# A three-gate attention kernel: TensorE's second phase written out, and three steps of its order moved

**Profiler page.** The page is one execution under the profiler, slowest core; times in us unless marked ns, Lnnn a source line. Parts: engine busy times, 40 slices in busy tenths (PEclk is TensorE's granted clock), DMA queues, the critical chain, the costliest instruction groups (busy, mean ns, idle before and its releaser), DMA issues.

```text
span 2748.7 us, 55718 instructions
## 1 busy us (share of the span) xinstructions
PE 1909.1 (69%) x18900; PEld 1266.6 (46%) x18900; DVE 2614.1 (95%) x1887; ACT 2016.3 (73%) x2495; POOL 2186.1 (80%) x1207
## 2 busy tenths in 40 slices
PE   4665466456645777778777787777767777777774
PEld 4665466456645544434444444433434444444431
DVE  7999999999998999999999999999999999999997
ACT  5788778878877577777777777777777777777774
POOL 8999999999997576776767767677676776767767
PEclk8788778778876677766767667676776667766665
DMA  9999989989991089898988999898898998988985
GB/s 336 410 373 333 317 301 330 331 305 312 333 322 44 16 302 302 298 304 304 307 297 298 306 304 309 289 303 296 306 303 296 306 302 299 314 292 298 307 284 213
DMA packets 250052, 811.11 MB, mean 295 GB/s; under 512 B 47866, under 2 KB 53284, under 8 KB 249892
## 3 DMA queue, kind: packets, MB, share of 16 engines
q1 hardware_dynamic: 246488, 802.33, 84.4%
q10 hardware_dynamic: 3404, 6.30, 0.6%
HBM read 532.19 MB, written 276.34 MB: 294 GB/s over the span
## 4 chain that ended last, share of the span: by engine, by line
POOL 44%; issue 29%; DVE 13%; PE 9%; ACT 2%; POOLq 1%; DMA 1%; DVEq 0%; ACTq 0%; SPq 0%
POOL image L468 23%; POOL scaled L428 15%; DVE scaled L794 5%; PE conv_ps L899 4%; POOL cmax_b L432 3%; DVE cmax_b L777 3%; DVE wmax L767 2%; PE csum_ps L890 1%; DVE normed L712 1%; PE gates_ps L1007 1%; PE turn_ps L828 1%; DVE gates_ps L692 1%; POOL z_h L444 1%; PE csum_ps L828 1%; POOL gate_ws L459 1%
## 5 line engine op out<-in xcount | busy, mean ns | idle before, releaser
L468 POOL TENSOR_TENSOR image<-image,scaled 128x1024 f32<-128x1024 f32 x499 | 1177.4, 2362 | 453.4 <-DVE scaled L794 453.2
L613 ACT ACTIVATE scaled<-image,small 128x1024 f32<-128x1024 f32 x502 | 622.4, 1240 | 378.9 <-POOL image L468 378.6
L794 DVE TENSOR_TENSOR scaled<-gates_ps,scaled 128x1024 f32<-128x1024 f32 x502 | 603.3, 1202 | 76.6 <-PE gates_ps L828 36.9
L559 ACT ACTIVATE normed<-image,small 128x1024 f32<-128x1024 f32 x512 | 628.9, 1231 | 25.9 <-DVE cmax_b L777 15.3
L518 ACT ACTIVATE normed<-image,small 128x1024 f32<-128x1024 f32 x512 | 589.2, 1151 | 77.5 <-issue 16.6
L428 POOL TENSOR_TENSOR scaled<-image 128x1024 f32<-128x1024 f32 x256 | 604.2, 2371 | 8.1 <-DVE wmax L705 4.3
L692 DVE SCALAR_TENSOR_TENSOR gates_ps<-image,small,gates_ps 128x1024 f32<-128x1024 f32 x480 | 592.8, 1280 | 0.0
L777 DVE TRANSPOSE_TENSOR_REDUCE cmax_b<-normed 128x64 f32<-128x2048 f32 x256 | 588.8, 2300 | 0.0
L767 DVE TENSOR_REDUCE wmax<-normed 128x16 f32<-128x2048 f32 x256 | 580.1, 2266 | 5.4 <-ACT normed L559 5.3
L890 PE MATMUL csum_ps<-normed,mean_strip 128*32 128x128 f32 x8192 | 445.3, 353 | 125.4 <-ACT normed L559 100.7
L1007 PE MATMUL gates_ps<-pix,gw_stack 54*128 54x512 bf16 (+2 forms) x1024 | 429.4, 505 | 119.0 <-DVE scaled L794 91.5
(11 more groups left out here) (100 smaller groups left out, 1315.2 us busy)
## 6 DMA issues: line engine op xcount, KB each, us to landing
image<-in_x SPq DMA_DIRECT2D x256, 1024.0 KB, 7.5
out<-image SPq DMA_DIRECT2D x512, 512.0 KB, 4.2
image<-in_x SPq DMA_DIRECT2D x480, 512.0 KB, 5.0
kept_pools<-pools ACTq DMA_DIRECT2D x16, 384.0 KB, 2.3
pools<-kept_pools SPq DMA_DIRECT2D x16, 384.0 KB, 4.6
pix<-via_s SPq DMA_DIRECT2D x240, 12.0 KB
bands<-via_lines SPq DMA_DIRECT2D x1, 2688.0 KB, 12.8
via_s<-ws_parts SPq DMA_DIRECT2D x64, 24.0 KB, 4.0
```

What stands on the lines that cost most here:

```text
L468: pool.tensor_tensor(image[:, r, f, :], image[:, r, f, :], scaled_unit(s, last), ALU.add).then_inc(added, 1)
L559: act.activation(normed[:, k % 2, f, :], image[:, k, f, :], ACT.Identity, scale=col(A, f), bias=col(D, f)).then_inc(normed_ready, 1)
L613: act.activation(scaled_unit(s, last), image[:, r, f, :], ACT.Identity, scale=col(A3, f), bias=col(D3, f)).then_inc(scaled_ready, 1)
L794: dve.tensor_tensor(unit_px, gates_ps[:, f, :], unit_px, ALU.mult).then_inc(gated, 1)
```

**Starting point.**

- time, median of 3: 2752.39 us
- profiled execution, time: 2750.43 us
- its span: 2748.7 us
- VectorE (DVE) busy: 2614.1 us, 95%
- GpSimd (POOL) busy: 2186.1 us, 80%
- ScalarE (ACT) busy: 2016.3 us, 73%
- TensorE (PE) busy: 1909.1 us, 69%
- mean granted TensorE clock: 0.718 of full
- DMA: 811.11 MB, mean 295 GB/s

**Task.**

```python
def _zpool(z): return jnp.stack([z.max(axis=1), z.mean(axis=1)], axis=1)
def _conv7(z, w, b):      # 7x7, padding 3, two channels in, one out
    ...
def _gate(z, w, b): return jax.nn.sigmoid(_conv7(_zpool(z), w, b))
# x: (16, 256, 128, 128) f32, axes N, C, H, W
mean = x.mean(axis=(0, 2, 3), keepdims=True)
var = x.var(axis=(0, 2, 3), keepdims=True)
x_norm = (x - mean) * jax.lax.rsqrt(var + EPS)
x_norm = x_norm * bn_w.reshape(1, -1, 1, 1) + bn_b.reshape(1, -1, 1, 1)
x1 = jnp.transpose(x_norm, (0, 2, 1, 3))
o1 = jnp.transpose(_gate(x1, wH, bH) * x1, (0, 2, 1, 3))
x2 = jnp.transpose(x_norm, (0, 3, 2, 1))
o2 = jnp.transpose(_gate(x2, wW, bW) * x2, (0, 3, 2, 1))
o3 = _gate(x_norm, wS, bS) * x_norm
out = (o1 + o2 + o3) / 3.0
return x + gamma * out
```

**Modification.** TensorE's loop over images 1 to 14 is written out, with an image number that is a constant. On TensorE the maximum taps of the pixel gate (`conv_s_max`) come first in their step, ahead of the row matmuls of `spread` and of the channel sums (`csum_unit`), which in those steps follow `spread`. In `spread` the transposes of the column gate, for both units of the first tile, come ahead of the waits for the stacked gates and the pixel rows, and they open the accumulation group in place of the matmul. On ScalarE the sigmoids move one step later and from behind `scale` to ahead of it, and the three parts of the stacking go to three steps (6, 7 and 8 after the turn, where all were in step 6). The pixel gate leaves for DRAM after 4 steps in place of 5, and the rows of the next image's first group are fetched after 5 in place of 6 steps in the upper half.

```diff
--- before.py
+++ after.py
@@ -71,8 +71,9 @@
              for n, taps in ((3, range(TAPS, 11)), (2, range(11, 2 * TAPS)))}
     W_MAX, S_MEAN, S_MAX = after_turn(1), after_turn(2), after_turn(3)
     TURNED, C_TURNED = after_turn(1), after_turn(2)
-    SPLIT_AT, SIGMOID, PICK_AT, STACK = after_turn(3), after_turn(4), after_turn(4), after_turn(6)
-    LEAVE_S, FIRST_S = after_turn(5), {t + 6 + part: part for t, part in TURN.items()}
+    SPLIT_AT, SIGMOID, PICK_AT = after_turn(3), after_turn(5), after_turn(4)
+    STACK, STACK_OLD, STACK_NEW = after_turn(6), after_turn(7), after_turn(8)
+    LEAVE_S, FIRST_S = after_turn(4), {t + (7 if part == LOW else 5): part for t, part in TURN.items()}
     S_ROWS = {4 * g - 4: g for g in range(1, GROUPS) if g != GROUPS // 2}
     S_ROWS.update({step: 0 if part == UP else GROUPS // 2 for step, part in FIRST_S.items()})
     assert all(s >= 4 * g - 4 for s, g in S_ROWS.items() if g)
@@ -80,7 +81,7 @@
     H_CONV = {13 + n: range(2 * n, 2 * n + 2) for n in range(TAPS)}
     H_SIGMOID = max(H_CONV) + 1
     FILL = UNITS - LEAD
-    assert max(SIGMOID) < UNITS - 3 and min(POOLS) > min(S_MAX) and min(EARLY) > max(SIGMOID) - UNITS
+    assert max(STACK_NEW) < UNITS and min(POOLS) > min(S_MAX) and min(EARLY) > max(SIGMOID) - UNITS
 
 
     TAIL = 12
@@ -587,7 +588,7 @@
                 act.activation(stack[0:OLD, :, groups], picked_ps[0:OLD, :, groups], ACT.Identity,
                                bias=col(ONES)[0:OLD]).then_inc(w_stacked, 1)
 
-            def stack_rest(m, part):
+            def stack_old(part):
 
                 g = part * PICKS
                 old = min(PICKS, GROUPS - 1 - g)
@@ -595,7 +596,6 @@
                 picked_ps = turn_ps[:, :, :].rearrange("p f (i c) -> p f i c", i=PICKS)
                 act.activation(stack[OLD:KBOTH, :, g + 1:g + 1 + old], picked_ps[OLD:KBOTH, :, 0:old], ACT.Identity
                                ).then_inc(w_stacked, 1)
-                stack_new(part, slice(2, PICKS))
 
             def scale(j, r, f, first=False, last=False):
 
@@ -641,16 +641,18 @@
                         normalise(m, k, f, fill or (first and s + LEAD < UNITS))
                     if goes(TURNED, s, fill, last):
                         csum_leaves(gate_image(j, TURNED[s]), TURNED[s], fill)
+                    if goes(SIGMOID, s, fill, last):
+                        sigmoids(gate_image(j, SIGMOID[s]), SIGMOID[s], fill)
                     if goes(STACK, s, fill, last):
                         stack_first(gate_image(j, STACK[s]), STACK[s], fill or (first and STACK[s] == LOW))
                     if not fill:
                         scale(j, s // HALVES, s % HALVES, first, last)
                     if goes(TURNED, s, fill, last):
                         take_pools(gate_image(j, TURNED[s]), TURNED[s], fill)
-                    if goes(SIGMOID, s, fill, last):
-                        sigmoids(gate_image(j, SIGMOID[s]), SIGMOID[s], fill)
-                    if goes(STACK, s, fill, last):
-                        stack_rest(gate_image(j, STACK[s]), STACK[s])
+                    if goes(STACK_OLD, s, fill, last):
+                        stack_old(STACK_OLD[s])
+                    if goes(STACK_NEW, s, fill, last):
+                        stack_new(STACK_NEW[s], slice(2, PICKS))
                     if s == H_SIGMOID and not last:
                         sigmoid_h(j + 1, fill)
 
@@ -990,26 +992,26 @@
             def spread(j, r, f, first=False):
 
                 g = r // GTILES
-                if r == 0 and f == 0:
-                    pe.wait_ge(h_sigmoid, j + 1)
+                if not (first and r == 0):
+                    pe.wait_ge(gated, unit(j, r, f) - 1)
+                if r == 0:
+                    if f == 0:
+                        pe.wait_ge(h_sigmoid, j + 1)
+                    for row in range(ROWS):
+                        turn(gates_ps[:, f, row * W:(row + 1) * W], gate_h[:, f * P:(f + 1) * P],
+                             start=row % QROWS == 0, stop=False)
                 if r in (0, TOP) and f == 0:
                     pe.wait_ge(w_stacked, STACKS * half_count(j, r // TOP) + 1)
                 if r in (GTILES, TOP + GTILES) and f == 0:
                     pe.wait_ge(w_stacked, STACKS * (half_count(j, r // TOP) + 1))
                 if r % GTILES == 0 and f == 0:
                     pe.wait_ge(s_rows[g % 2], 2 * 16 * (j * (GROUPS // 2) + g // 2 + 1))
-                if not (first and r == 0):
-                    pe.wait_ge(gated, unit(j, r, f) - 1)
                 rows = KROWS if r == 0 else KSAME if r % GTILES else KBOTH
                 for q in range(QUADS):
                     px = (r % GTILES) * TPX + q * QPX
-                    dst = gates_ps[:, f, q * QPX:(q + 1) * QPX]
-                    last = pe.matmul(dst, gw_stack[0:rows, g, f * P:(f + 1) * P], pix[0:rows, g % 2, px:px + QPX],
-                                     start=(r == 0), stop=(r == TILES - 1), skip_group_check=True)
-                    if r == 0:
-                        for row in range(QROWS):
-                            last = turn(dst[:, row * W:(row + 1) * W], gate_h[:, f * P:(f + 1) * P],
-                                        start=False, stop=False)
+                    last = pe.matmul(gates_ps[:, f, q * QPX:(q + 1) * QPX], gw_stack[0:rows, g, f * P:(f + 1) * P],
+                                     pix[0:rows, g % 2, px:px + QPX], start=False, stop=(r == TILES - 1),
+                                     skip_group_check=True)
                 last.then_inc(gates_ready, 1)
 
             pe.wait_ge(picker, PICKERS)
@@ -1018,7 +1020,10 @@
                 for s in range(FILL if fill else 0, UNITS):
                     m, k, f = pooled_unit(j, s)
                     pooling = not (last and s + LEAD >= UNITS)
-                    if pooling:
+                    s_first = goes(S_MAX, s, fill, last)
+                    if s_first:
+                        conv_s_max(gate_image(j, S_MAX[s]), S_MAX[s])
+                    if pooling and not s_first:
                         csum_unit(m, k, f, fill)
 
                     if s + 1 < UNITS and not fill:
@@ -1027,6 +1032,8 @@
                         if fill:
                             pe.wait_ge(consts, CONSTS)
                         spread(j + 1, 0, 0, fill)
+                    if pooling and s_first:
+                        csum_unit(m, k, f, fill)
                     if s in EARLY and not (last and EARLY[s][0] == UP):
                         part, taps = EARLY[s]
                         conv_w_mean(gate_image(j, part), part, taps)
@@ -1038,8 +1045,6 @@
                         conv_w_max(gate_image(j, W_MAX[s]), W_MAX[s])
                     if goes(S_MEAN, s, fill, last):
                         conv_s_mean(gate_image(j, S_MEAN[s]), S_MEAN[s])
-                    if goes(S_MAX, s, fill, last):
-                        conv_s_max(gate_image(j, S_MAX[s]), S_MAX[s])
                     if goes(PICK_AT, s, fill, last):
                         pick_gates(gate_image(j, PICK_AT[s]), PICK_AT[s])
                     if s in H_CONV and not last:
@@ -1047,7 +1052,7 @@
 
             steps(-1, fill=True)
             steps(0, first=True)
-            with pe.Fori(1, N - 1) as j:
+            for j in range(1, N - 1):
                 steps(j)
             steps(N - 1, last=True)
```

**Predicted.** VectorE was taken to set the pace, with 76 us of gaps to win from; 30 us at the image change plus 18 us behind ScalarE's scale gave 48 us, about 2705 us; with 3 us added, 2708 us, range 2694 to 2733.

**After the run.** Run time went down by 2.5%.

| | before | after |
|---|---|---|
| time, median | 2752.1 us | 2680.2 us |
| ratio after/before | | 0.9745, 95% interval 0.9726 to 0.9765 |
| span of the profiled execution | 2748.7 us | 2679.0 us |
| VectorE busy | 2614.1 us, 95% | 2605.8 us, 97% |
| GpSimd, ScalarE busy | 2186.1, 2016.3 us | 2188.2, 2024.9 us |

What follows compares the result with a forecast made beforehand.

Steps and rivals of the forecast that it cites:

- That VectorE binds and its gaps are what can be won: Second phase: VectorE takes about 113 us an image, idle 4 to 5 us; only these gaps, 76 us in all, can be won.
- 0.3 to 0.6 us an image: Wait left at unit 1 after the image change; about 30 of the 36.9 us behind the column gates come back.
- a wait of 1.05 us as the one at unit 1 without a jump: Image change: VectorE waits 2.77 us after the loop's jump back, 1.05 us where the loop is entered without a jump.
- 18 of 31.0 us as winnable: Gate stages: taps first, later sigmoids and spread stacking win about 18 us behind ScalarE's scale; the last image lacks this cause.
- 3 us were added for new waits: Allowance for small new waits: picking comes later and TensorE's next row matmuls stand close behind it.
- Written out, TensorE loses the 2.00 us of the jump; the transposes ahead take what is left: Image change: writing out removes TensorE's 2.00 us without issue; unit 0's transposes ahead of the rows' wait absorb the remaining late start.
- The gate stages: Twice an image ScalarE waits 3.98 us for maximum taps, its scale is late, and VectorE waits 1.09 us; most goes.
- The way to the slower side: Later split and picking make row matmuls miss VectorE by 2 us net, 28 times: about 2810 us; over 2% slower, chance 0.04.

**Why the prediction was wrong.**

**The main cause of the outcome.** In the second phase VectorE sets the pace, and the change closed nearly all of its gaps: the waits of its gate multiply fell from 76.1 to 14.4 us, 61.7 of the 69.7 us by which the span became shorter. Two places carried them. At the image change TensorE came late with the gates of unit 1; writing out the loop alone took the kernel from 2748 to 2729 us, and with the column gates ahead of the rows' wait as well to 2707 us. At the stages that build the gates ScalarE waited for TensorE's maximum taps with a scale behind them, and did its three stackings in one step; the new order there, with the earlier fetch of the pixel rows, gave the other 27 us, to 2680 us. Two kernels that differ in nothing but this order took 2710.41 and 2681.95 us.

**That VectorE binds and its gaps are what can be won: right in the main.** After the change VectorE is busy 97% of the span, and its work did not change. But 8.3 us of the gain lie outside the gaps, in its recorded busy time (2614.1 to 2605.8 us).

**The direction: right; the size: too small.** 44 us were forecast and 72 measured, so 2708 us missed 2680 us, and the range ended at 2694. The step that failed is the sizing of what is left of each gap. It set about 31 of the 76 us as staying or coming back, where 14 stayed. These 17 us and the 8.3 us of busy time are nearly all of the 28 us by which it missed.

- At the image change the prediction left 0.3 to 0.6 us an image, 7 of 36.9 us. Nothing was left: with the change in, TensorE is ready 1.3 us ahead of VectorE. The prediction also read a wait of 1.05 us as the one at unit 1 without a jump. It stands at unit 0 of image 1 (start 1067.83); unit 1 follows at 1071.16 without a wait.
- Behind ScalarE's scale it took 18 of 31.0 us as winnable, because part of the waits lie in the last image. The right idea was given a size without adding up the rows. Five waits at the end of the trace before, from 0.39 to 2.83 us, make 7.35 us, so 23.6 us were winnable, and 23.5 went (31.0 to 7.5).
- 3 us were added for new waits, because splitting and picking come later. They did not come: the waits behind the row matmuls fell from 8.2 to 6.9 us.
- A closed gap is worth more than the idle time shown. A gate multiply that comes behind a gap begins after the end of the instruction ahead of it; without a gap it begins about 0.08 us before that end (in the kernel after one begins at 1504.66, where the reduction ahead of it runs from 1502.47 for 2.27 us, to 1504.74). There were 69 such gaps before and 19 after, and 50 times 0.08 us are 4 us, as an estimate. It fits half of the 8.3 us by which VectorE's busy time fell; another 3.1 us lie in VectorE's seven additions of the last image, which took 19.2 us before and 16.1 after.

**"Written out, TensorE loses the 2.00 us of the jump; the transposes ahead take what is left": right in this order, and half of the story.** Written out alone, VectorE's wait at the image change fell from about 2.7 to 0.76 us, and with the column gates ahead it was gone. But the same was had without moving them: the whole change with the old order of `spread` took 2681.95 us. What moved in their place is the fetch of the pixel rows, one step earlier, which the prediction did not name. Written out with that fetch alone the kernel took 2710.41 us; without the fetch and without the column gates' place, all else as in the change, 2695.88 us. The two are substitutes, because both take TensorE's wait for the rows (1.37 us in the trace of the kernel that is only written out) off the way to unit 1.

**The loop's share depends on how far TensorE is ahead at the jump.** Writing the loop out gave 19 us in the kernel before and about 10 us when it was the last thing to be done. In the kernel before TensorE is late even without the jump, by the 0.76 us that stay when the loop alone is written out, and its whole pause reaches VectorE: 2.00 and 0.76 us make 2.76, and 2.77 were measured. With everything changed but the loop TensorE has a lead of 1.3 us at unit 1, and of a pause of 1.56 us only 0.26 reach VectorE. The column gates' place in turn gave 10 us with the loop kept and 23 us with it written out: with the loop kept the pauses at the 13 jumps grew from 25.3 to 46.4 us in sum. So no single share can be named for a part; what else is there decides it.

**The gate stages: right in mechanism, with less detail than the rows give.** The prediction said that ScalarE waits for the maximum taps, that its scale is late, and that this costs VectorE twice an image. The two waits of an image both lie where the upper half's gates are built, and have two causes: at unit 28, behind the sigmoids, 15.1 us in all before the change, and at unit 30, behind the stackings, 0.57 us in each of 15 images, 8.6 in all:

```profile
1510.15 1.02 ACT L596 ACTIVATE gw_stack<-turn_ps 48x1024 bf16<-48x1024 f32 x1
1511.20 0.68 ACT L587 ACTIVATE gw_stack<-turn_ps,small 64x512 bf16<-64x512 f32 x1
...
1512.91 1.23 ACT L613 ACTIVATE scaled<-image,small 128x1024 f32<-128x1024 f32 x1
...
1514.25 1.23 DVE L794 TENSOR_TENSOR scaled<-gates_ps,scaled 128x1024 f32<-128x1024 f32 x1 [0.57 <-ACT scaled L613]
```

Both are gone after the change. ScalarE's wait for the taps fell from 3.98 to 1.37 us. With the taps alone put back in their old place the kernel took 2698.41 us, 18 us more, and the waits behind the scale rose from 7.5 to 21.6 us; the wait at unit 30 stayed away there, so it is not the taps' place that closed it.

**The way to the slower side** (split and picking a step later make the row matmuls late) did not come, as the fall of the waits behind the row matmuls shows.

What stays open: why the waits behind ScalarE fell by 9 us when only the column gates were moved in the written-out kernel (in every second image the wait at unit 28 is missing); no run separates it. The later sigmoids and the spread stacking were not put back one by one, so their shares stay open too.

**What to carry to other kernels.**

Where one engine sets the pace, list its waits by releaser, add up for each the rows that the change can't reach (first and last passes), and take the rest as gone if the releaser comes out ahead of the engine that waits; trimming each term for safety cost this prediction its range. How much of a pause reaches the engine that sets the pace is the pause less the lead of the engine that pauses, so measure the lead first. Ask of every hidden latency what else would hide it: two parts that remove the same wait are worth one, and a part that is worth 23 us beside one neighbour can be worth nothing beside another. In such a change even a line that seems housekeeping, here a fetch one step earlier, belongs in the sum.

**What the runs showed of the hardware.**

The jump back of TensorE's loop, whose body holds some 900 matmuls, leaves TensorE idle each time, and not for the same time: at the 13 jumps of the kernel before for 1.43 to 3.25 us (25.3 in all), with the column gates ahead and the loop kept for 3.16 to 5.05 us (46.4), with everything changed but the loop for 1.05 to 3.31 us (22.7). At all 39 jumps the normalised unit that TensorE takes next was ready before it stopped, also where a row names that unit's engine as what ended the wait. At the same place in the written-out kernels it has no idle time. The page's row of the instruction queue differs with it; in the kernel with the loop and in the kernel after, in this order:

```profile
q8 instruction: 144, 2.36, 0.3%
```

```profile
q8 instruction: 120, 1.97, 0.3%
```

The 24 packets more, 16.4 KB each (2.36 MB by 144), stand against 13 jumps, close to two a jump; all three kernels of this study with the loop have 144 packets, all seven written out have 120. The Trainium skill, "Runtime: NRT & Kernel Launch", section "Instruction fetch mechanics", says that a taken branch whose target is not in the engine's window of two instruction pages makes it fetch the target by DMA before it goes on. The packets and the pauses agree with that. The DMA records of the three traces with the loop also show why the pauses differ. A packet of the instruction queue starts 2.48 to 2.74 us ahead of TensorE's next matmul at 36 of the 39 jumps, and up to 3.17 us at the other three, and takes 0.9 to 1.6 us itself. The pause is the part of this time in which TensorE has nothing left to do. In the kernel before the packet starts 0.1 to 1.1 us before TensorE stops (12 of 13 jumps), with the column gates ahead 0.6 to 1.0 us after (11 of 13). In both it starts 1.0 to 1.8 us after VectorE's multiply of unit 31 has ended (23 of 26), so TensorE's earlier arrival did not bring the packet forward. What starts it was not tested.
